# Keys-first prologue with lagging vector steps, and rounding and layer-norm moments on ScalarE from the first loop body on

### What does this kernel compute?

```python
ctrl = xn @ W_ctrl + b_ctrl      # update gate, angles, candidate, q, k, v, alpha, beta, output gate
q, k, v = (silu(causal_conv4(part, w)) for each)
q = q * rsqrt(sum(q * q) + 1e-12); k likewise        # per head of 8
def step(carry, x):                                  # 256 steps in order
    vec, St = carry
    vp = einsum('bpi,pij->bpj', vec.reshape(b, D // 2, 2), W_block)
    rot = stack([x1 * ca - x2 * sa, x1 * sa + x2 * ca])      # ca, sa = cos, sin of the angles
    vec_new = u * rot + r * c                                # u: gate, r = 1 - u, c: candidate
    pred = einsum('bhij,bhi->bhj', St, kt)
    S_new = at * St + bt * (kt outer (vt - pred))
    read = einsum('bhij,bhi->bhj', S_new, qt)
s = (concat([rmsnorm(reads), rmsnorm(vecs)]) @ W_out + b_out) * sigmoid(og)
g = silu(fp4_linear(silu(gate) * up, w_down))        # gate, up = fp4_linear(xn, ...)
out = x + s * g
```

### Which lines change?

Chunk 0's keys are projected first, with alpha and beta; 16 small DMAs copy them straight into the new layout, and VectorE prepares them alone. Body 0 no longer waits for queries, gates and rotations: its vector steps begin with pair 6 and catch up, three or so to a pair, by the last one. Queries, gates and rotations of chunk 0 now go through DRAM as those of later chunks do; GpSimd multiplies the rotations of chunk 0 and prepares its queries during body 0. Chunk 0's feed-forward input is quantized in the prologue instead of in body 0, and the projections of chunk 1 move from the prologue into body 0, between the feed-forward matmuls. ScalarE rounds the angles from chunk 1 on (before: from 3 on) and computes the layer norm's moments from chunk 2 on (before: from 4 on); that was VectorE's work. Bodies 0 and 1 get orders of their own on every engine. The core of the diff:

```diff
 PREP = 15
-LN_ACT, ANG_ACT = 4, 3
+LN_ACT, ANG_ACT = 2, 1
 RELAY = 16 * NB
+DONE = {"xnt": 1, "q": 2, "k": 3, "ang": 4, "v": 5, "cand": 6, "gates": 7, "ab": 8, "rot": 9}
+DONE0 = {"xnt": 1, "k": 2, "ab": 3, "v": 4, "ang": 5, "gates": 6, "cand": 7, "rot": 8, "q": 10}
+EVAC = {"xnt": 1, "q": 2, "k": 3, "ang": 4, "v": 5, "cand": 6, "gates": 7, "ab": 8}
+EVAC0 = {"xnt": 1, "k": 2, "ab": 3, "v": 4, "ang": 5, "cand": 6, "gates": 7, "q": 8}
+LAG = 6
+KEYS_SP = 12
 
...
+        def relay_keys(eng, b0, b1):
+
+            eng.wait_ge(s["pj_evac"], EVAC0["k"])
             for b in range(b0, b1):
...
+        def prep_keys(eng, tt):
+
+            ab = ABL[0]
+            st = s["prep0"]
+            kk = KK[0]
+            k0, k1, kh0, kh1 = (kk[:, :, n, :] for n in range(4))
+            eng.wait_ge(s["k0_ri"], 1)
+            tt(kk[:, :, 0:2, :].rearrange("q m x (h i) -> q h i m x", i=HD),
+               LB[0][:, :, 1, :].rearrange("q (h i) (m x) -> q h i m x", i=HD, x=2),
+               bcast(sr[:, :, CT:2 * CT].rearrange("q h (m x) -> q h m x", x=2), 2, HD), MUL).then_inc(st, 1)
+            eng.wait_ge(st, 1)
+            tt(PR[:, 0], k1, k0, MUL).then_inc(st, 1)
+            eng.wait_ge(st, 2)
...
+            bc = BC[0][:, 0]
+            tt(heads_m(T1[:, :, :]), heads_m(k0), coef_m(bc), MUL).then_inc(st, 1)
+            eng.wait_ge(st, 7)
+            tt(heads_m(k1), heads_m(k1), coef_m(a0), MUL).then_inc(st, 1)
+            eng.wait_ge(*relaid(lb_v, 0))
+            tt(heads(T2[:, :, :]), heads(even(LB[0], 2)), coef(bc), MUL).then_inc(st, 1)
+            eng.wait_ge(st, 10)
+            tt(k1, k1, T1[:, :, :], SUB).then_inc(st, 1)
+            eng.wait_ge(st, 11)
+            tt(odd(LB[0], 2), odd(LB[0], 2), T2[:, :, :], SUB).then_inc(st, 1)
+
...
+            def store_queries():
+                sp.wait_ge(s["pj_evac"], EVAC0["q"])
+                sp.dma_start(qkscr[0, :, :, 0, :].rearrange("b c t -> c b t"), ZQ[:, :, 0, :]).then_inc(zqk_st, 16)
+
+            def load_queries():
+                sp.wait_ge(zqk_st, 16)
+                sp.dma_start(LB[0][:, :, 0, :], qkscr[0, :, :, 0, :].rearrange("b (h l) t -> (b h) l t", l=LO)).then_inc(lb_qk[0], 16)
+
...
-                load_x((1, 0))
-                relay_qk(sp, 0, 11)
+                relay_keys(sp, 0, KEYS_SP)
                 store_v((0, 0))
                 load_v((0, 0))
-                relay_rest(sp, 0, 10)
+                store_rest((0, 0))
+                store_queries()
+                load_x((1, 0))
+                load_rest((0, 0))
+                load_queries()
                 store_qk((0, 1))
                 load_qk((0, 1))
                 store_v((0, 1))
...
+                x_scaled((0, 0))
+                x_round((0, 0))
...
-                angle_rest((0, 0))
...
-                ret_cand((0, 0))
+                angle_rest((0, 0))
                 pool.wait_ge(cact, 3)
                 g.tensor_tensor(wq_src[:, :].rearrange("q (n b) -> q n b", b=QB), wq_h[:, :].rearrange("q (n b) -> q n b", b=QB),
                                 bcast(wq_s[:, 1, :], 2, QB), MUL).then_inc(cact, 1)
+                ret_cand((0, 0))
+                rotations((0, 0))
...
                 if c == 0:
-                    x_scaled(ch)
+                    x_scaled(nxt)
+                    x_round(nxt)
                     angle_rest(nxt)
-                    x_round(ch)
+                    prep_queries(pool, g.tensor_tensor)
+                    ln_offset(nxt2)
+                    h_scaled(ch)
                     ret_cand(nxt)
                     rotations(nxt)
+                    prepb_norm(pool, g.tensor_tensor, nxt)
+                    prepb_pair(pool, g.tensor_tensor, nxt)
+                    h_round(ch)
+                elif c == 1:
+                    reads_odd(prv)
+                    angle_rest(nxt)
+                    reads_even(prv)
+                    ln_offset(nxt2)
                     x_scaled(nxt)
+                    ret_cand(nxt)
+                    rotations(nxt)
                     prepb_norm(pool, g.tensor_tensor, nxt)
+                    gates(prv)
+                    prepb_pair(pool, g.tensor_tensor, nxt)
                     x_round(nxt)
-                    prepb_pair(pool, g.tensor_tensor, nxt)
+                    h_scaled(ch)
                     angle_rest(nxt2)
-                    h_scaled(ch)
+                    ln_offset(nxt3)
                     h_round(ch)
+                    reads_norm(prv)
                     ret_cand(nxt2)
                     rotations(nxt2)
...
+            def squares_keys():
+                act.wait_ge(lb_qk[0], RELAY)
+                a.activation(SQ[:, :, CT:], LB[0][:, :, 1, :], ACT.Square).then_inc(s["k0_sq"], 1)
+
+            def squares_queries():
+                act.wait_ge(*relaid(lb_qk, 0))
+                a.activation(SQ[:, :, 0:CT], LB[0][:, :, 0, :], ACT.Square).then_inc(s["sq_ready"], 1)
...
+                evac_ab((0, 0))
+                store_ab()
+                relay_keys(act, KEYS_SP, NB)
+                evac_qkv((0, 0), 2, first=True)
+                load_ab()
+                evac_ang((0, 0))
+                a.activation(warm[:, :], eps[:, 0:1], ACT.Sqrt)
+                squares_keys()
+                norms_sqrt_half(1, s["k0_st"], s["k0_ss"])
+                ln_sqrt((0, 1))
+                sine((0, 0))
+                evac_cand((0, 0))
+                evac_gates((0, 0))
+                ln_normal((0, 1))
+                evac_rotations((0, 0))
                 evac_qkv((0, 0), 0, first=True)
-                evac_qkv((0, 0), 1, first=True)
-                evac_ang((0, 0))
-                relay_qk(act, 11, NB)
-                evac_qkv((0, 0), 2, first=True)
-                evac_cand((0, 0))
-                sine((0, 0))
-                evac_gates((0, 0))
-                store_ab()
-                squares((0, 0))
-                norms_sqrt((0, 0))
-                load_ab()
-                relay_rest(act, 10, NB)
                 copy_xnt((0, 1))
-                out_gate((0, 0))
-                evac_qkv((0, 1), 0)
-                evac_qkv((0, 1), 1)
-                evac_ang((0, 1))
-                evac_qkv((0, 1), 2)
-                evac_cand((0, 1))
                 for n in range(2):
                     act.wait_ge(wt_tr, n + 1)
                     a.activation(w_gu[:, n, :], (GATE_B, UP_B)[n][:, 0:F], ACT.Copy).then_inc(wt_ev, 1)
                 act.wait_ge(wt_tr, 3)
                 a.activation(w_dn[:, 0:2, :], T_B[:, 0:256].rearrange("q (n d) -> q n d", d=128), ACT.Copy)
                 a.activation(w_dn[0:F - 256, 2, :], T_B[0:F - 256, 256:384], ACT.Copy).then_inc(wt_ev, 1)
+                copy_xqt((0, 0))
+                x_offset((0, 1))
 
...
                 if c == 0:
+                    silu_gate(ch, 0)
+                    evac_qkv(nxt, 0)
+                    silu_gate(ch, 1)
+                    squares_queries()
+                    evac_qkv(nxt, 1)
+                    silu_gate(ch, 2)
+                    evac_ang(nxt)
+                    angle_round(nxt)
+                    silu_gate(ch, 3)
+                    evac_qkv(nxt, 2)
+                    evac_cand(nxt)
                     sine(nxt)
+                    norms_sqrt_half(0, s["st_ready"], s["ss_ready"])
+                    ln_moments(nxt2)
                     evac_gates(nxt)
+                    evac_ab(nxt)
+                    out_gate(ch)
                     evac_rotations(nxt)
-                    ln_sqrt(nxt2)
-                    x_offset(ch)
+                    squares(nxt)
                     ln_normal(nxt2)
+                    norms_sqrt(nxt)
+                    h_offset(ch)
                     copy_xnt(nxt2)
-                    squares(nxt)
-                    norms_sqrt(nxt)
-                    copy_xqt(ch)
+                    copy_xqt(nxt)
                     evac_qkv(nxt2, 0)
                     evac_qkv(nxt2, 1)
-                    silu_gate(ch, 0)
+                    silu_gate(nxt, 0)
                     evac_ang(nxt2)
-                    x_offset(nxt)
-                    silu_gate(ch, 1)
+                    angle_round(nxt2)
                     evac_qkv(nxt2, 2)
-                    silu_gate(ch, 2)
                     evac_cand(nxt2)
-                    silu_gate(ch, 3)
                     sine(nxt2)
-                    copy_xqt(nxt)
+                    ln_moments(nxt3)
+                    squares(nxt2)
                     evac_gates(nxt2)
+                    evac_ab(nxt2)
                     evac_rotations(nxt2)
                     out_gate(nxt)
-                    ln_sqrt(nxt3)
-                    h_offset(ch)
-                    squares(nxt2)
                     norms_sqrt(nxt2)
                     ln_normal(nxt3)
                 elif c < NC - 1:
-                    silu_gate(ch, 0)
+                    if c > 1:
+                        silu_gate(ch, 0)
                     if has(c, 2):
```

(226 more changed lines are left out.)

144 lines of the change are left out of this document (97 added, 47 removed).

### Where does the old version spend its time?

The page is one execution under the profiler, slowest core; times in us unless marked ns, Lnnn a source line. Parts: engine busy times, 40 slices in busy tenths (PEclk is TensorE's granted clock), DMA queues, the critical chain, the costliest instruction groups (busy, mean ns, idle before and its releaser), DMA issues.

```text
span 518.3 us, 6039 instructions
## 1 busy us (share of the span) xinstructions
PE 384.7 (74%) x1311; PEld 229.8 (44%) x1311; DVE 448.1 (86%) x1715; ACT 248.3 (48%) x494; POOL 362.3 (70%) x290
## 2 busy tenths in 40 slices
PE   6969549746894898779977888789879486485625
PEld 2333225225434463546464536364537173274514
DVE  4844948956699999999999999999999999999972
ACT  2354454366249454845585448654654224133321
POOL 2350144818986996699869976898699759923941
PEclk9997959966997599768977996689776655566565
DMA  4164409300841294129331942074408210301323
GB/s 130 41 90 43 102 5 194 76 6 1 182 103 26 55 198 96 27 47 203 89 60 30 203 124 42 20 166 108 83 15 183 58 20 1 101 2 20 75 67 82
DMA packets 152106, 41.14 MB, mean 79 GB/s; under 512 B 135235, under 2 KB 150019, under 8 KB 152070
## 3 DMA queue, kind: packets, MB, share of 16 engines
q1 hardware_dynamic: 149326, 39.92, 36.7%
q10 hardware_dynamic: 2744, 0.85, 1.1%
HBM read 21.36 MB, written 18.09 MB: 76 GB/s over the span
## 4 chain that ended last, share of the span: by engine, by line
DVE 49%; PE 17%; POOL 13%; ACT 8%; issue 6%; DMA 3%; SPq 3%; DVEq 0%; ACTq 0%; POOLq 0%
DVE R L1245 7%; DVE MP L1354 6%; DVE S L1376 5%; DVE D_B L1359 5%; DVE D_B L1366 5%; DVE VP L1317 4%; POOL PQ L573 3%; PE PJ L1581 3%; DVE D_B L1324 3%; DVE S L1384 3%; PE PJ L1593 3%; DVE D_B L1178 2%; PE GATE_B L1619 2%; DMA LB<-ZR 2%; DVE HID L1205 2%
## 5 line engine op out<-in xcount | busy, mean ns | idle before, releaser
L1581 PE MATMUL PJ<-XC,w_tap 128*128 128x512 f32 x192 | 93.0, 631 | 4.2 <-ACT XC L840 3.8
L573 POOL TENSOR_TENSOR PQ<-S,Q 128x2048 f32<-128x2048 f32 (+4 forms) x25 | 73.4, 2965 | 3.5 <-DVE S L1384 3.4
L1581 PEld LDWEIGHTS PJ<-XC,w_tap 128*128 128x128 f32 x192 | 38.2, 202 | 50.2 <-issue 43.7
L1376 DVE SCALAR_TENSOR_TENSOR S<-S,GA,D_B 128x64 f32<-128x64 f32 x256 | 59.2, 273 | 0.0
L1317 DVE TENSOR_TENSOR VP<-LB,D_B 128x48 f32<-128x48 f32 x256 | 57.9, 226 | 0.0
L1354 DVE TENSOR_TENSOR MP<-S,K_B 128x256 f32<-128x256 f32 x128 | 53.6, 419 | 4.1
L1366 DVE TENSOR_TENSOR D_B<-K_B,DT 128x256 f32<-128x256 f32 x128 | 54.2, 423 | 1.4
L1359 DVE TENSOR_REDUCE D_B<-MP 128x32 f32<-128x256 f32 x128 | 53.5, 418 | 0.0
L1324 DVE TENSOR_REDUCE D_B<-VP 128x16 f32<-128x48 f32 x256 | 51.8, 202 | 0.0
L1593 PE MATMUL PJ<-YA,w_rot 128*128 128x512 f32 x32 | 25.9, 954 | 29.5 <-ACT RET L896 27.9
L527 POOL TENSOR_TENSOR HID<-HID,h_s 128x1408 f32<-128x1408 f32 x8 | 20.7, 2589 | 38.2 <-DVE h_s L1184 38.2
(11 more groups left out here) (228 smaller groups left out, 943.7 us busy)
## 6 DMA issues: line engine op xcount, KB each, us to landing
z_scratch<-ZR SPq DMA_DIRECT2D x7, 768.0 KB, 4.7
LB<-z_scratch SPq DMA_DIRECT2D x7, 768.0 KB, 6.3
OC<-reads_scratch SPq DMA_DIRECT2D x16, 256.0 KB, 3.3
qk_scratch<-ZQ SPq DMA_DIRECT2D x7, 512.0 KB, 3.8
LB<-qk_scratch SPq DMA_DIRECT2D x7, 512.0 KB, 4.5
v_scratch<-ZV SPq DMA_DIRECT2D x8, 256.0 KB, 3.5
LB<-v_scratch SPq DMA_DIRECT2D x8, 256.0 KB, 3.6
reads_scratch<-VH SPq DMA_DIRECT2D x8, 256.0 KB, 3.4
```

The costliest lines, as they stand in the source:

```text
L573: g.tensor_tensor(PQ[x][:, m0:m1, :, 0:HD].rearrange("q m (h j) i -> q (m h) j i", j=HD), S[:, slot:slot + n].rearrange("q m h j i -> q (m ...
L1376: ins = v.scalar_tensor_tensor(S[:, new, hl].rearrange("q j i -> q (j i)"), S[:, slot, hl].rearrange("q j i -> q (j i)"), GA[p][:, hl, m:m ...
L1581: ins = mm(o, w_tap[:, TAP_OF[u], j, :], XC[:, :, j:j + CT], start=(j == 0), stop=(j == TAPS - 1))
```

### How long did it take before?

| | |
|---|---|
| time, median of 3 runs | 519.16 us |
| profiled execution, its own time | 520.09 us |
| its span | 518.3 us |
| DVE busy | 448.1 us (86%) |
| PE / ACT / POOL busy | 384.7 / 248.3 / 362.3 us (74 / 48 / 70%) |
| first load of keys for the loop (line 1339) | at 49.8 us |
| chain that ended last, by engine | DVE 49%, PE 17%, POOL 13%, ACT 8%, issue 6%, DMA 3%, SP queue 3% |

### What was predicted before the run?

The prediction took VectorE to bound the kernel from about 162 us, with the gains ahead of that: 519 - 11 (start) - 9 (idle time) - 3 (work) + 4 (given back) = 500 us, range 486 to 514 us.

### Did it help?

Change in run time: +5.5%.

The kernel after takes 549.23 us (median of 4 runs, 547.31 to 549.39) against 520.13 us for the kernel before on the same chip: ratio 1.0549, 95% interval 1.0512 to 1.0585. It is 29 us slower. The profiled execution has a span of 547.5 us (before: 518.3 us).

The account below looks back on a forecast made before the run.

Parts of the forecast that it names:

- The start of body 0 near 39 us: Loop start: with keys needing one projection, one relay and one norm, body 0 starts near 39 us, not 49.8 us.
- The start as a gain of the whole: Loop start: the earlier start of body 0 was counted as 11 us off the kernel's whole time.
- Nine microseconds less idle time in the first two bodies: Bodies 0 and 1: moments on ScalarE take away VectorE's layer-norm wait; 9 us of idle time counted as gain.
- The layer norm's wait of 11.9 us: First two bodies: VectorE idles 11.9 us behind ScalarE's layer-norm root; moving the moments to ScalarE removes that wait.
- Three microseconds less work on VectorE: First two bodies: statistics of 0.79 us a chunk and two roundings leave VectorE, counted as 3 us gained.
- Four microseconds given back: Bodies 0 and 1: late pair dots of chunk 1, GpSimd's preparation behind them and halved operations lose 4 us.
- After 162 us nothing changes: From about 162 us on: VectorE bounds the kernel, busy 57.03 of 58 us, and nothing there changes.
- The way to the other side: Bodies 0 and 1 stall if chunk 1's rotations come 20 us later: 526 us; slower by over 1% given 0.12.

### Why was the prediction wrong?

The forecast was 500 us, from 519 - 11 (earlier start of body 0) - 9 (less idle time in the first two bodies) - 3 (less work) + 4 (given back). Measured: 549.2 us.

**Main cause.** In bodies 0 to 2 of the kernel after the time is not set by VectorE but by a chain through the other three engines: projections of the next chunk on TensorE, their evacuation and sine on ScalarE, the angles' remainder (what rounding leaves of the angles, which the sine needs) and pair preparation on GpSimd, the gates, and then the feed-forward matmuls whose results VectorE multiplies. The new orders put chunk 0's feed-forward rounding and the layer norm's moments (mean and variance) ahead of that chain in the engines' queues. With four placements changed, and the keys-first prologue and the lagging steps kept, the kernel took 518.6 us, ratio 0.9986 to the kernel before: the four are as large as the whole loss, and what is left of the change nets to nothing. One by one: the remainder of chunk 2's angles ahead of chunk 0's hidden rounding on GpSimd 12.0 us, of chunk 3's angles likewise (ahead of chunk 2's input rounding and chunk 1's hidden scaling) 5.1 us, the moments of chunks 2 and 3 back on VectorE 7.1 us, chunk 0's hidden scaling behind chunk 1's preparation 6.0 us, each uncertain by about 3 us; the four in one kernel 30.6 us.

So two steps of the prediction failed. It took VectorE for what sets the time in the first bodies, so that its start, its idle time and its work would come off the time (11, 9 and 3 us); and it priced what the new orders hold up at 4 us, where the four placements measured 30.6 us.

Each engine took its work in the order of its program: GpSimd did 13.5 us of feed-forward and read work from 109.1 to 122.5 us while chunk 2's angles lay ready from 110.3 us. The Trainium skill, "TensorE: Matmul & The Clock Gate", section "Architectural detail: the array is 16× 32×32, not 1× 128×128", states that the queues of ScalarE, VectorE and GpSimd are strictly first in, first out. The trace agrees: the remainder, ready to be taken at 110.3 us, began at 122.5 us, and moving this one operation of 1.26 us was worth 12.0 us.

**Point by point.**

- The start of body 0 near 39 us, a gain of 11 us: right. It came at 37.0 us, 12.8 us earlier.
- The start as a gain of the whole: wrong. This is the first step that failed. VectorE was idle for 26.7 us in bodies 0 to 2 of the kernel before, nearly all of it in waits for the other engines, so an earlier start alone makes these waits longer. The chain of the others did not start earlier: chunk 1's first projection moved from 40.1 to 53.6 us. TensorE comes to chunk 0's rotations 7.9 us later (38.4 against 30.5 us), behind a wait of 7.2 us for ScalarE's gates, and then has chunk 0's query projection, the transposes of the rounded weights and the first feed-forward product ahead of chunk 1. With the four placements changed VectorE still begins 12 us early and body 3 begins 0.9 us early. That the later projections are what spends the start is read from the traces; no run moved them back.
- Nine microseconds less idle time in the first two bodies: the wrong sign, and the largest error. It rose there from 25.9 to 60.3 us, and in the first three bodies by 44 us, to 70.7 us.
- The layer norm's wait of 11.9 us (0.7 us of it ahead of body 0) gone with the moments on ScalarE: wrong, it became 22.9 us. The trace names the operation that released the wait, not what held that operation up. With the moments of chunk 3 put ahead of chunk 2's sine the wait in body 1 fell by 11.5 us and the time by 5.7 us; the next wait grew by 7.3 us. The moments were in fact a cost: they stand on the chain, and with them back on VectorE the time fell by 7.1 us (4.2 us between the two traced executions).
- Three microseconds less work on VectorE: 2.3 us, and nothing of it is seen in the time; giving VectorE the statistics back made the kernel faster, not slower.
- Four microseconds given back because chunk 1's pair dots (the dot products within a pair of steps that GpSimd's preparation needs) stand at the last pair of body 0: the mechanism is right, the term was mis-sized. The two waits measured 1.6 and 6.5 us, and with chunk 0's hidden scaling moved behind that preparation the time fell by 6.0 us. What the new orders cost in the other queues the term left out.
- After 162 us nothing changes: wrong for body 2, which became 9.8 us longer; right from body 3 on (286.1 against 287.2 us).
- The way to the other side: chunk 1's projections queue later, the rotations come 20 us later, 526 us. The kind was right, a late chain that stalls bodies 0 and 1, and so was the direction, at a chance of 0.12. It fits what spends the earlier start; the four placements, which are the 30 us, it does not name. I also misread a row: the rotations near 107 us in the kernel before are chunk 2's, which came 30 us later; chunk 1's moved from 63.8 to 80.8 us.

What would have led to it: asking of each wait in bodies 0 and 1 what the releasing engine had been waiting for. In bodies 0 and 1 of the kernel before VectorE's waits were already on ScalarE and GpSimd, and the chain that ended last went through no VectorE operation from 59.1 to 135.1 us.

The Trainium skill, "Perfetto Trace Analysis", section "Optimization Strategy", says to find the gaps on the most contended engine, to see what blocks each, and to make that dependency start sooner. The trace agrees only in part: cutting the wait for the named dependency by 11.5 us was worth half of that, 5.7 us; the operation two steps further back was worth 12.0 us.

### What carries over to other kernels?

Where an engine that is busy nearly all the time still waits in some stretch, something else may bound that stretch; an earlier start or less work on it there then turns into longer waits unless the chain that feeds it starts earlier too. Compare a few events of that chain (first projection, sine, gate, for each chunk) between two kernels: the one whose lateness grows from event to event shows where, and the queue of the engine just before each jump shows what was put ahead. In a software pipeline written by hand, put what the next chunks wait for ahead of work that only has to be done by the end, on every engine.

### What did the runs show of the hardware that was not expected?

- A short wait of TensorE cost more than itself here. Chunk 1's four rotation matmuls took 1.98 us where TensorE came to them from other matmuls, and 3.48 us where it had stood idle for 2.92 us before: the first lie in a stretch with a granted clock of 1.00 (77.8 to 79.8 us), the second in one with 0.55 (81.4 to 85.0 us). In the prologue of the kernel after, the clock is 0.50 from 23 to 43 us; it fell within a wait of 2.4 us and stayed there through one of 7.2 us, and chunk 0's rotations take 3.75 us where the kernel before has 1.96 us at 1.00. 0.50 is the lower of the two levels, 1.2 of 2.4 GHz. Matmuls at the lower clock are thus a part of why the chain is 13.5 us late at its first event; no run separates that part.
- Moments on ScalarE are slow for their size: four tiles of 128x128 take 2.95 us (eight operations of 0.3 to 0.4 us, each with an accumulator read of 0.19 us), and in body 1 the root behind them needs a table load of 1.28 us, which it needed behind VectorE's statistics too. VectorE's statistics of four such tiles take 0.79 us and 0.38 us in the kernel before.
